# Reordering GpSimd's bounce in a causal attention stage, and the projection tasks in a single-head attention stage

## The edit

In stage D (`layer1`) GpSimd issues the first half of a group's bounce ahead of the k splits, the rstd and the second stage of the norm, and the second half ahead of the q splits. In stage C the task order becomes k0, x0, k1, x1, v0, v1, q0, q1, two to a step from step 0 on; the context of batch b + 2 is converted in step 3 of batch b (before: that of b + 1 in step 0 of b); the statistics of the norm move from step 2 to step 0, its application from step 3 to step 2. The places at which stage C hands over to D on GpSimd are set anew.

```diff
--- before.py
+++ after.py
@@ -995,23 +995,28 @@
             bounce_in(0)
         for G in range(GROUPS):
             b, g = divmod(G, NG)
+            if layer1 and G + 1 < GROUPS:
+                bounce_out(G + 1)
             if g == 0 and b and b + 1 < NB:
                 split("k", b + 1, 0)
             if g == 1 and b + 1 < NB:
                 split("k", b + 1, 1)
             if layer1 and g == 0 and b + 2 < NB:
                 rstd_of(b + 2)
+            if layer1 and g == 3 and b:
+                second_stage(b - 1)
             if G + 1 < GROUPS:
-                bounce_out(G + 1)
+                if layer1:
+                    bounce_in(G + 1)
+                else:
+                    bounce_out(G + 1)
             if g == 0 and b + 1 < NB:
                 split("q", b + 1, 1)
             if g == 1 and not layer1 and b + 2 < NB:
                 rstd_of(b + 2)
-            if layer1 and g == 3 and b:
-                second_stage(b - 1)
             if g == 3 and b + 2 < NB:
                 split("q", b + 2, 0)
-            if G + 1 < GROUPS:
+            if not layer1 and G + 1 < GROUPS:
                 bounce_in(G + 1)
             if layer1 and g == 0 and b + 2 < NB:
                 rotate_even(b + 2)
@@ -1661,8 +1666,9 @@
     NPREP = 8
 
 
-    SLOTS = {1: (("x0", "x1"), ("k0",)), 2: (("k1", "q0"), ("q1",)), 3: (("v0",), ("v1",))}
-    TASKS = [n for t in (1, 2, 3) for part in SLOTS[t] for n in part]
+    SLOTS = {0: (("k0",), ("x0",)), 1: (("k1",), ("x1",)), 2: (("v0",), ("v1",)), 3: (("q0", "q1"), ())}
+    TASKS = [n for t in range(TB) for part in SLOTS[t] for n in part]
+    BY_ACT = [n for n in TASKS if n[0] != "v"]
     k = Kit(nc, prefix, shared["banks"])
     sb, sem = k.sb, k.sem
     k.zone(*zones["raw"])
@@ -1711,7 +1717,7 @@
 
     def hi_number(b, name):
 
-        return 6 * b + TASKS.index(name) + 1
+        return len(BY_ACT) * b + BY_ACT.index(name) + 1
 
     def ge(eng, s, value):
         if value > 0:
@@ -1926,19 +1932,19 @@
                 G = TB * b + t
                 mask_and_max(G, t, par, b)
                 yield b, 2 * t
-                if t == 2 and b + 2 < NB:
-                    norm_stats(b + 2)
                 one, two = SLOTS.get(t, ((), ())) if not last else ((), ())
                 for name in one:
                     low_part(name, b + 1, 1 - par)
                 if not (first and t == 0):
                     pt_low(G - 1, (t - 1) % TB)
-                if t == 3 and b + 2 < NB:
-                    norm_apply(b + 2)
                 for name in two:
                     low_part(name, b + 1, 1 - par)
                 if not (first and t < 2):
                     output(G - 2, b - 1 if t < 2 else b, (t - 2) % TB)
+                if t == 0 and b + 2 < NB:
+                    norm_stats(b + 2)
+                if t == 2 and b + 2 < NB:
+                    norm_apply(b + 2)
                 yield b, 2 * t + 1
 
         yield from batches(batch)
@@ -1988,6 +1994,8 @@
         act.wait_ge(small_in, 48)
         for name in TASKS:
             high_part(name, 0, 0)
+            if name == "v1":
+                context_high(1)
             yield name
 
         def batch(b, par, last):
@@ -1995,13 +2003,13 @@
             for t in range(TB):
                 G = TB * b + t
                 one, two = SLOTS.get(t, ((), ())) if not last else ((), ())
+                if t == 3 and b + 2 < NB:
+                    context_high(b + 2)
                 for name in one:
                     high_part(name, b + 1, 1 - par)
                 if not (first and t == 0):
                     pt_high(G - 1, (t - 1) % TB)
                 exponential(G, t)
-                if t == 0 and not last:
-                    context_high(b + 1)
                 yield b, 2 * t
                 for name in two:
                     high_part(name, b + 1, 1 - par)
@@ -2032,20 +2040,21 @@
         yield "norm"
         context_low(0)
         yield "context"
+        v_low(0, 0)
+        context_low(1)
+        yield "values"
         rstd_of(1)
         yield "norm"
-        v_low(0, 0)
-        yield "values"
 
         def batch(b, par, last):
-            if not last:
-                context_low(b + 1)
-            yield b, 0
             if b + 2 < NB:
                 rstd_of(b + 2)
-            yield b, 1
+            yield b, 0
             if not last:
                 v_low(b + 1, 1 - par)
+            yield b, 1
+            if b + 2 < NB:
+                context_low(b + 2)
             yield b, 2
         yield from batches(batch)
 
@@ -2191,15 +2200,19 @@
                 if at == (27, 7):
                     next(of_b)
             for at in of_b:
-                if at in ((NB - 2, 3), (NB - 1, 0), (NB - 1, 2), (NB - 1, 3)):
+                if at in ((NB - 2, 3), (NB - 1, 0)):
                     next(of_c)
+                if at == (NB - 1, 2):
+                    run_to(of_c, "norm")
                 if at == (NB - 1, 1):
                     next(of_d)
             for at in of_c:
-                if at in ((1, 2), (2, 2), (3, 0), (4, 0), (4, 1), (4, 2), (5, 0), (5, 1), (6, 0), (6, 2)):
+                if at in ((1, 2), (2, 2), (3, 0), (4, 0), (6, 0), (6, 2)):
                     next(of_d)
-                if at == (4, 1):
-                    next(of_d)
+                if at == (4, 2):
+                    run_to(of_d, ("k", 0))
+                if at == (5, 0):
+                    run_to(of_d, ("rope", 1))
                 if at == (3, 2):
                     for sem in again:
                         pool.sem_clear(sem)
```

## The program it belongs to

```python
def _L1_xattn_ref(query, key, value, mask, q_w, q_b, k_w, k_b, v_w, v_b):
    q = einsum('nkm,qm->nkq', query, q_w) + q_b
    k = einsum('nkm,qm->nkq', key, k_w) + k_b
    v = einsum('nkm,vm->nkv', value, v_w) + v_b
    scores = einsum('nqd,nkd->nqk', q, k) / sqrt(256)
    weights = softmax(where(mask, -1e9, scores), axis=2)
    return einsum('nqk,nkv->nqv', weights, v)

# inside _L1_ffn_ref: 16 heads of 16, rotary positions, causal mask
q_in = k_in = _apply_rope(xh, sin, cos)
scores = where(causal, einsum('bqhd,bkhd->bhqk', q, k) / 4, -inf)
ctx = einsum('bhqk,bkhd->bqhd', softmax(scores), v)
x1 = _layer_norm(x + ctx @ out_proj_w.T + out_proj_b, ln1_w, ln1_b)
# then 8 experts, top 2, and a second layer norm

x = x + tanh(g_xattn[0]) * _L0_xattn_ref(_layernorm(x), ctx_1024, ctx_1024, ...)
x = x + tanh(g_ffn[0]) * _L0_ffn_ref(_layernorm(x), ...)
x = x + tanh(g_xattn[1]) * _L1_xattn_ref(_layernorm(x), ctx_1024, ctx_1024, mask, ...)
x = x + tanh(g_ffn[1]) * _L1_ffn_ref(_layernorm(x), ...)
```

## Baseline

| | |
|---|---|
| median of three runs | 1926.26 us |
| profiled execution, its own time | 1922.36 us |
| its span | 1920.5 us |
| TensorE busy | 1753.3 us (91%) |
| VectorE busy | 1306.7 us (68%) |
| ScalarE busy | 837.6 us (44%) |
| GpSimd busy | 752.8 us (39%) |
| chain that ended last, TensorE's share | 66% |
| mean granted TensorE clock | 0.943 of full speed |

### One profiled run, no edit

The page is one execution under the profiler, slowest core; times in us unless marked ns, Lnnn a source line. Parts: engine busy times, 40 slices in busy tenths (PEclk is TensorE's granted clock), DMA queues, the critical chain, the costliest instruction groups (busy, mean ns, idle before and its releaser), DMA issues.

```text
span 1920.5 us, 31507 instructions
## 1 busy us (share of the span) xinstructions
PE 1753.3 (91%) x10372; PEld 1102.1 (57%) x10372; DVE 1306.7 (68%) x3520; ACT 837.6 (44%) x1713; POOL 752.8 (39%) x960
## 2 busy tenths in 40 slices
PE   5899999998889999999987888999999998899996
PEld 2333333333248888888866767454555554577785
DVE  3777787776835555556677777767777778567765
ACT  1476776665642222222233343564555555512220
POOL 3232323322213333333434242455354642246656
PEclk8799999998779999999999999998998998999998
DMA  5633455435110000000021127453244433030000
GB/s 156 147 107 71 98 131 134 101 71 121 46 37 1 1 0 0 0 1 1 17 63 33 51 74 136 99 113 78 59 101 103 113 81 87 3 96 20 20 18 25
DMA packets 91343, 125.46 MB, mean 65 GB/s; under 512 B 13736, under 2 KB 45888, under 8 KB 91200
## 3 DMA queue, kind: packets, MB, share of 16 engines
q1 hardware_dynamic: 85056, 121.54, 26.1%
q0 software_dynamic: 6144, 2.12, 0.6%
HBM read 80.55 MB, written 42.99 MB: 64 GB/s over the span
## 4 chain that ended last, share of the span: by engine, by line
PE 66%; DVE 11%; DMA 8%; issue 6%; ACT 4%; POOL 3%; SPq 0%; DVEq 0%; POOLq 0%; ACTq 0%
PE banks L111 33%; PE banks L476 8%; PE banks L452 6%; PE banks L440 6%; PE banks L519 5%; PE banks L510 4%; DMA A_QS<-A_scratch_m 3%; ACT A_PT L823 2%; DMA A_scratch_m<-A_MT 2%; DMA D_QS<-D_scratch_m 1%; PE banks L495 1%; DVE banks L654 1%; PE banks L460 1%; PE banks L553 1%; DVE banks L1883 1%
## 5 line engine op out<-in xcount | busy, mean ns | idle before, releaser
L658 DVE TENSOR_REDUCE A_nm<-banks 128x2 f32<-128x1024 f32 x256 | 310.0, 1223 | 133.7 <-PE banks L440 133.2
L823 ACT ACTIVATE A_PT<-banks 128x512 f32<-128x512 f32 x512 | 277.9, 595 | 173.4 <-PE banks L452 170.3
L654 DVE CUSTOM_DVE_ANT_0 banks<-banks,D_mask_s 128x128 f32<-128x128 f32 (+3 forms) x512 | 238.3, 517 | 78.2 <-PE banks L440 77.2
L823 ACT ACTIVATE D_PT<-banks 128x512 f32<-128x512 f32 (+1 forms) x384 | 181.1, 524 | 200.9 <-PE banks L460 200.3
L111 PE MATMUL banks<-B_w_hi,B_x_hi 128*128 128x512 f32 x512 | 206.3, 403 | 1.4 <-DVE A_o_tmp L687 1.4
L111 PE MATMUL banks<-B_w_lo,B_x_hi 128*128 128x512 f32 x512 | 203.9, 398 | 0.0
L111 PE MATMUL banks<-B_w_hi,B_x_lo 128*128 128x512 f32 x512 | 203.8, 398 | 0.0
L1479 DVE SCALAR_TENSOR_TENSOR all_X<-banks,B_gates,all_X 128x256 f32 (+1 forms) x160 | 77.0, 481 | 143.9 <-PE banks L111 142.9
L1631 POOL TENSOR_TENSOR B_acc_b<-B_acc_b,B_scaled 128x256 f32<-128x256 f32 x160 | 118.6, 741 | 117.3 <-ACT B_scaled L1574 109.4
L440 PEld LDWEIGHTS banks<-A_KS,A_QS 48*128 48x128 f32 x512 | 52.1, 199 | 186.7 <-issue 135.9
L440 PE MATMUL banks<-A_KS,A_QS 48*128 48x512 f32 x512 | 137.7, 534 | 13.6 <-DMA A_KS<-A_scratch_k 7.5
(11 more groups left out here) (305 smaller groups left out, 3829.5 us busy)
## 6 DMA issues: line engine op xcount, KB each, us to landing
A_QS<-A_scratch_q SPq DMA_DIRECT2D x32, 256.0 KB, 3.7
A_KS<-A_scratch_k SPq DMA_DIRECT2D x32, 256.0 KB, 6.6
D_QS<-D_scratch_q SPq DMA_DIRECT2D x32, 256.0 KB, 3.9
D_KS<-D_scratch_k SPq DMA_DIRECT2D x32, 256.0 KB, 6.9
all_X<-in_x_dram SPq DMA_DIRECT2D x8, 512.0 KB, 7.7
A_c_t<-in_ctxT_dram SPq DMA_DIRECT2D x8, 512.0 KB, 8.7
A_scratch_q<-A_q_hi SPq DMA_DIRECT2D x16, 256.0 KB
A_scratch_q<-A_q_lo SPq DMA_DIRECT2D x16, 256.0 KB
```

The lines of the kernel that those rows point to most:

```text
L654: made = dve.tensor_tensor_reduce(s_ps[:, buffer(i), e, 0:n], s_ps[:, buffer(i), e, 0:n], mask_s[:, S - n:S], -1.0, BIG, ALU.add, ALU.min, ...
L658: dve.tensor_reduce(nm[:, G % 2, :].rearrange("p (e u) -> p e u", e=2)[:, :, u], s_ps[:, i % 2, :, 0:n], axis=AX.X, op=ALU.max, negate=Tru ...
L823: act.activation(PT[:, 2 * u + e, 0:n], ring[:, bank_of[key], 0:n], ACT.Exp, scale=DH ** -0.5).then_inc(act_took, 1)
```

## A guess before measuring

TensorE was taken to bound both changed stages. 18 us from the single-head stage plus 5 from the causal stage make 23, less 4 for the clock: 1926 - 19 = 1907 us, range 1896 to 1920.

## Measured

New time over old: 0.9869, so faster.

The kernel after took 1896.08 us (median of four runs, 1889.97 to 1898.22) against 1925.63 us for the kernel before (four runs, 1910.82 to 1929.0). The ratio is 0.9869 with a 95% interval of 0.9828 to 0.9911, which is 25 us less by the ratio (17 to 33); the medians stand 29.5 us apart.

The account below looks back on a forecast made before the run.

Parts of the forecast that it names:

- the two places: Single-head stage, waits for x_lo, c_lo and k_lo, 18 us to go; causal stage, waits for bounced maxima, 5 us.
- 18 us of waits were to go: Single-head stage: of 27.6 us that TensorE's first key and query matmuls wait, 18 go; 9 kept.
- the mechanism: Single-head stage: a projection task each side of the transposes, contexts converted about one step earlier; 18 of 27.6 us go.
- The chain of the last query's high and low parts: Single-head batch change: next scores wait for q1's low part, 0.69 plus 0.75 us, mostly covered by other TensorE work.
- the 9 us: Single-head stage: kept of the 27.6 us for the last query's chain and for waits that only move.
- The way to the slower side: Seven single-head batch changes wait some 5 us anew: 35 us against 23 saved, 1938 us; slower 0.06.
- The earlier bounce in the causal stage: Causal stage: bounce issued ahead of a split comes about 2 us sooner; 5 of 7.2 us of waits go.
- For the clock 4 us were taken off: Both stages: granted clock moves between 0.89 and 1.00; a denser TensorE may be granted less, 4 us off.

## Review

### Why the prediction was right, and where a step was wrong

It forecast 1907 us, 19 us less, in a range of 1896 to 1920; measured were 1896.1, at the edge of the range, with a gain of 25 us by the ratio (17 to 33). The direction and the two places were right.

The main cause of the gain is that TensorE waits less in both places, as was said. Its idle time over the whole profile fell by 15 us (167.2 to 152.1): in the single-head stage from 35.4 to 26.0, less 4.1 that it now waits at the entry to the stage, and in the causal stage from 40.6 to 33.5. Its busy time fell by 9 us (1753.3 to 1744.3) for the same 10372 matmuls. But the terms of the sum were off in both directions, and that the total came so near is partly luck. Step by step:

- **In the single-head stage 18 us of waits were to go, after 9 of 27.6 were kept for new and moved ones: too much.** TensorE waited 11.3 us for the low part of the transposed x, 8.6 for the context's and 7.8 for the keys'. In the kernel after there are 2.8 us for the keys' inside the stage and 4.1 for the first context at the entry, so about 21 us went, as the mechanism said; but 19.9 us came in (next point). By idle time the stage gained 9.4 us less the 4.1, and with this stage's changes alone the kernel took 10.6 us less (2.1 to 18.8). Earlier contexts alone gave 6.7 us (0.4 to 13.3) and left 21.6 us of waits for the transposed x and the keys. So by the waits the larger part is the order, one projection task on each side of the transposes; the times are too close to say so.
- **The chain of the last query's high and low parts was held to be covered most of the time, inside the 9 us: wrong in size and reason.** TensorE waited 19.9 us for the queries' low parts, in five places of up to 6.8 us. It was not the parts' own 0.69 and 0.75 us. The change had also moved the application of the norm to the end of step 2, in front of these low parts in VectorE's queue and beside GpSimd's subtractions for the values and the context, and there 24 tensor_scalar of VectorE took 29.1 us instead of 8.2. With the norm applied one step later, behind the queries' low parts and mostly clear of GpSimd, and both queries left in the last step, the wait was 0.2 us, and the kernel took 1875.7 us, 20 us less than the kernel after. The prediction had not looked at what the moved instructions would run beside.
- **The way to the slower side (both queries in one step, about 5 us anew at each of seven batch changes) named the right place and nearly the size (4.0 us on average, at five), but not the cause**, as the same run shows.
- **The earlier bounce in the causal stage was counted as 5 us: somewhat low.** With this reorder alone the kernel took 7.5 us less (1.7 to 13.3). The waits for the bounced maxima gave about 3 us of that (7.2 to 4.3); 2.8 us of waits for a tile that ScalarE copies out of PSUM (D_c_t) and 1.7 for two others went too, which the prediction had not counted. TensorE's idle time in the stage fell by 7.8 us (40.6 to 32.8).
- **For the clock 4 us were taken off, since a denser TensorE might be granted less: not borne out.** The mean granted clock was 0.943 in the profile of the kernel before and 0.946 in that of the kernel after, and over the timed runs 0.943 (25 runs) and 0.948 (four); with the causal reorder alone it was 0.943 and with the single-head changes alone 0.944. TensorE fell to half speed around its waits: a wait of 3.1 us for the bounced maxima was followed by some 13 us at half speed. The page "TensorE: Matmul & The Clock Gate" of the Trainium skill, section "What's actually happening", says that half rate is the default and that activity releases it; the traces agree in that. What a given wait costs in this way they do not settle: a wait of 1.5 us had some 10 us at half speed behind it, one of 6.8 us about 3.5, and the causal reorder removed the spells in the middle of the stage while others came at its ends.

What stays open: how much of the gain is each of the new order's moves by itself, since the keys in step 0 can't be had without the earlier contexts; why the waits for ScalarE in the causal stage went with the reorder; whether the two parts together give more than their sum (18 us against 25, within the intervals); what the norm's place beside GpSimd and its place in VectorE's queue each cost; and the last part of the causal stage, which has half-clock spells in every trace (in the kernel after 0.71 of full speed over 1590 to 1650 us), which no run here moved. One trace per kernel also can't say how often such a spell falls where.

### What to carry to other kernels

When tasks share a buffer in turn, put other work of the engine between them, and read the gain from the waits that name the buffer's last reader; but list for every moved instruction what runs beside it in its new place, too. A tensor_scalar of VectorE from SBUF to SBUF belongs where GpSimd is idle, and behind what TensorE is waiting for: here one step's difference was worth 20 us, more than the waits for bounced data and late contexts together. Before a half-clock spell that went away is counted as a gain, compare the idle time and the mean granted clock of the whole stage: with the causal reorder alone the spells in the middle went and as much half speed stood elsewhere in the stage.

### What the runs showed of the hardware

- VectorE's tensor_scalar (f32, SBUF to SBUF, 128x256) takes 0.40 us alone; four of them took 1.4 us with GpSimd idle or just ending an instruction, and 2.4 to 7.8 us where they ran beside its instructions. They did not share evenly, and they did not wait for the end of GpSimd's whole run either: beside back-to-back instructions of GpSimd each tensor_scalar began with one of them and ended about when it did (1.44, 2.52 and 3.67 us beside 1.30, 2.45 and 3.54). A memset held one up as well (3.69 us over one of 3.66). GpSimd's own instructions mostly kept their length (its subtraction for the context 2.54 us on average against 2.44 before, one at 3.02). The kernel before had shown it already, beside the additions of the stage ahead, where the four took 3.54 us instead of 1.37:

```profile
912.83 3.54 DVE L1858 TENSOR_SCALAR C_xn<-all_X,C_mv,C_rstd 128x256 f32<-128x256 f32 x4
```

  The page "SBUF — State Buffer" of the Trainium skill, section "Who interferes with whom", has the rule: a tensor_scalar in a two-port mode and any GpSimd instruction exclude each other, and the later one is blocked until the other is finished. The traces agree with the exclusion and show that here it was VectorE that lost; that these instructions ran in a two-port mode no trace shows.
- Behind a wait of 6.8 us TensorE's 128x512 matmuls took 0.79 and 0.63 us instead of 0.40, and the granted clock over the 5 us in which they ran (1010 to 1015 us of the kernel after) was 0.60, on its way from half to full speed. The two levels, 1.2 and 2.4 GHz, are those of the page "TensorE: Matmul & The Clock Gate" of the Trainium skill, section "What's actually happening".
- How long TensorE stays at half speed behind a wait did not go by the wait's length: some 13 us behind a wait of 3.1 us, some 10 behind one of 1.5 (both in the kernel before), some 3.5 behind one of 6.8 (kernel after).
